# Four-layer recurrent stack: the convolution folded into Wp, the state space stage packed by batch pairs, its softplus moved to VectorE

### What is the reference?

```python
# layer 0, tanh RNN: h_t = tanh(x_t @ Wx + b + h_{t-1} @ Wh);  x1 = x + h
# layer 1, state space layer (N = 64 states, K = 4 taps, conv_w from cond)
x_pad = jnp.pad(x, ((0, 0), (K - 1, 0), (0, 0)))
conv = conv_b + sum((x_pad[:, k:k + L, :] * conv_w[k, 0] for k in range(K)))
proj = conv @ Wp + bp
B_t = jax.nn.softplus(proj[..., :N])
C_t = jnp.tanh(proj[..., N:])
u = x @ Ws + bs
A = -jax.nn.softplus(A_log)
dt = jax.nn.softplus(dt_log)
decay = 1.0 + dt * A
state = decay * state + dt * b_t * u_t      # one token, y_t = c_t * state
x2 = x1 + y @ Wo + bo
# layer 2, LSTM: A = x2_t @ Wx + b + h_{t-1} @ Wh, gates i, f, o, g;  x3 = x2 + h
# layer 3, a matrix per batch row: out = x3 + x3 @ (base + x_a @ x_b^T)
```

### What does the change do?

The four taps of the convolution are multiplied into Wp once (16 scaled copies of Wp blocks), and TensorE computes B and C directly from x1 as 16 accumulating products each; the convolution's bias goes through Wp once into the bias. The state space stage holds batches 0 and 1 on partitions 0 to 63 and batches 2 and 3 on partitions 64 to 127, with 64 columns. Its softplus polynomial (five coefficients after the leading one in place of seven) is evaluated on VectorE, spread over six steps in two places of each step. x1 is added in PSUM by a product with the identity, the output product uses a Wo padded to 128 rows, and ScalarE evacuates one block per step instead of four at once. The steps of the other work are moved. The preparation is adapted: loads of Wp, Ws and Wo come earlier, and the matrices of the last layer are built one in two steps.

```diff
-XT_STEP = 0
-OUT_STEPS = [1, 2, 6, 13]
...
+XT_STEP = 3
+OUT_STEPS = [4, 10, 11, 28]
+SSM_MMS = [("u", TAPS - 1, b) for b in range(KB)] + [(c, k, b) for c in "BC" for k in range(TAPS) for b in range(KB)]
+SSM_CUTS = [0, 8, 20, 32, 36]
+EXP_STEP = 2
+SERIES_STEP = 3
+CT_STEP = 5
+L0_STEP = 5
+X1_STEP = 5
+WO_STEP = 9
+X2_STEP = 10
+HOLD_STEPS = [29, 30, 31]
+HS = CT * NB // 2
+HT = HS // 2
+LOG1P = (1.9999999998028126, 0.66666679307440023, 0.39998690902876916, 0.28620722106320493, 0.21393250697162652, 0.24413067815745709)
 ARRIVE_STEP = 20
-L2_STEP = 14
-L2_MM = 4
-L2_ALL = GB * KB
+L2_STEP = 12
...
-                def convolve(b):
-
-                    pool.wait_ge(S["tap_ready"], TAPS * (b + 1))
-                    for k in range(1, TAPS):
-                        ins = Q.tensor_tensor(conv[:, b, :, :], conv[:, b, :, :], taps[k - 1][:, b, :, :], ALU.add)
-                        if k < TAPS - 1:
-                            step(ins)
-                    ins.then_inc(S["conv_ready"], 1)
...
-                    if w["mid"]:
-                        for b in range(KB):
-                            if s == CONV_STEPS[b]:
-                                convolve(b)
-                        if s == SSM_STEP + 3:
-                            pool.wait_ge(S["exp_ready"], 1)
-                            Q.tensor_scalar(den[:, :], ez[:, :], 2.0, None, ALU.add).then_inc(S["den_ready"], 1)
-                        if s == SSM_STEP + 4:
-                            pool.wait_ge(S["recip_ready"], len(RECIP_CUTS) - 1)
-                            step(Q.tensor_tensor(sr[:, :], ez[:, :], rden[:, :], ALU.mult))
-                            step(Q.tensor_tensor(qr[:, :], sr[:, :], sr[:, :], ALU.mult))
-                            step(Q.tensor_scalar(pol_a, qr[:, :], 1.0 / 15, None, ALU.mult))
-                        if s == SSM_STEP + 5:
-                            for c in (13, 11, 9, 7, 5):
-                                series(1.0 / c)
-                        if s == SSM_STEP + 6:
-                            pool.wait_ge(S["ssm_out"], 3)
-                            step(Q.tensor_scalar(drive[:, :], uu[:, :], spt[:, 1:2], None, ALU.mult))
-                            series(1.0 / 3)
-                            series(1.0, last=True)
-                            step(Q.tensor_scalar(pol_b, pol_a, 2.0, None, ALU.mult))
-                            step(Q.tensor_tensor(bt[:, :], pol_b, zmax[:, :], ALU.add))
-                            Q.tensor_tensor(drive[:, :], drive[:, :], bt[:, :], ALU.mult).then_inc(S["drive_ready"], 1)
-                        if s == SCAN_STEP:
-                            pool.wait_ge(S["scan_ready"], 1)
-                            Q.tensor_tensor(y[:, :], states[:, :, :].rearrange("p t n -> p (t n)"), ct[:, :], ALU.mult
-                                            ).then_inc(S["y_ready"], 1)
-                        if s == WO_STEP + 1:
-                            pool.wait_ge(S["wo_out"], KB)
-                            Q.tensor_tensor(x2[:, :, :, :], x2[:, :, :, :], x1T[1 - par][:, :, HALO:HALO + CT, :], ALU.add
-                                            ).then_inc(S["x2_ready"], 1)
...
-                def conv_taps(a, z):
-
...
+                        if WPK_STEP <= s < WPK_STEP + TAPS * KB // 2:
+                            if s == WPK_STEP:
+                                act.wait_ge(d_ssm, 16 * 4)
+                            for u in range(2 * (s - WPK_STEP), 2 * (s - WPK_STEP + 1)):
+                                k, b = u // KB, u % KB
+                                A.activation(wpk[:, k, b, :], wp[:, b, :], ACT.Copy, scale=condT[:, b, k:k + 1]).then_inc(wpk_ready, 1)
...
-                        if s == XT_STEP + 3:
+                        if s == XT_STEP + 1:
                             act.wait_ge(S["xT_mm"], 1)
                             A.activation(xT[1 - par].rearrange("p b t n -> p b n t"),
                                          psX[:, :].rearrange("p (b n t) -> p b n t", b=KB, n=NB),
                                          ACT.Identity).then_inc(S["xT_ready"], 1)
-                        if s == L0_STEP + KB:
-                            act.wait_ge(S["l0_mm"], 1)
...
+                        if L0_STEP < s <= L0_STEP + KB:
+                            m = s - L0_STEP - 1
+                            act.wait_ge(S["l0_mm"], m + 1)
+                            A.activation(xr[1 - par][:, m, :, :],
+                                         (psA, psX if known == 0 else psB)[m % 2][:, TOK * m:TOK * (m + 1)].rearrange("p (t n) -> p t n", n=NB),
+                                         ACT.Identity, bias=b_rsc[:, m:m + 1], scale=xscale_r[:, :]).then_inc(S["l0_ready"], 1)
                     if w["mid"]:
-                        if s < KB:
-                            conv_taps(TAPS * s, TAPS * (s + 1))
-                        if s == WO_STEP + 1:
-                            act.wait_ge(S["x2_ready"], 1)
+                        if s == EXP_STEP:
+                            act.wait_ge(S["b_mm"], 1)
+                            A.activation(zabs, psS[:, 0:HS], ACT.Abs, bias=b_BC[:, 0:1]).then_inc(S["act_done"], 1)
+                            act.wait_ge(S["act_done"], 1)
+                            A.activation(ez, zabs, ACT.Exp, scale=-1.0).then_inc(S["exp_ready"], 1)
+                        if s == EXP_STEP + 1:
+                            A.activation(zmax, psS[:, 0:HS], ACT.Relu, bias=b_BC[:, 0:1]).then_inc(S["exp_ready"], 1)
+                        if s == CT_STEP:
+                            act.wait_ge(S["c_mm"], 1)
+                            A.activation(ct, psB[:, 0:HS], ACT.Tanh, bias=b_BC[:, 1:2]).then_inc(S["ct_ready"], 1)
+                        if X2_STEP <= s < X2_STEP + 2:
+                            act.wait_ge(S["wo_mm"], 1)
+                            for b in range(2 * (s - X2_STEP), 2 * (s - X2_STEP + 1)):
+                                A.activation(x2[:, b, :, :], psX[:, TOK * b:TOK * (b + 1)].rearrange("p (t n) -> p t n", n=NB),
+                                             ACT.Identity, bias=b_out[:, b:b + 1]).then_inc(S["x2_ready"], 1)
+                        if s == X2_STEP + 2:
+                            act.wait_ge(S["x2_ready"], KB)
+                            if p["lstm"]:
+                                act.wait_ge(S_last["x3_ready"], len(PIECES))
                             A.activation(x2s[1 - par], x2[:, :, :, :], ACT.Copy, scale=2 * H_SCALE)
-                        if s == SSM_STEP + 3:
-                            act.wait_ge(S["ssm_mm"], 1)
...
+                        if L2_STEP < s <= L2_STEP + GB:
+                            u = s - L2_STEP - 1
+                            g, b = u // KB, u % KB
+                            h, hb = b // HB, b % HB
+                            act.wait_ge(S["l2_mm"], u + 1)
+                            A.activation(xl[1 - par][:, :, h * HG + g * HB + hb, :],
+                                         psI[b % 2][:, TOK * b:TOK * (b + 1)].rearrange("p (t n) -> p t n", n=NB), ACT.Identity,
+                                         bias=b_lsc[:, h, g, hb:hb + 1],
+                                         scale=xscale[:, g // (G - 1):g // (G - 1) + 1]).then_inc(S["l2_ready"], 1)
...
-                    if s == RECIP_STEP:
-                        if part == 0:
...
+                    if s == SERIES_STEP and part == 0:
+                        vec.wait_ge(S["exp_ready"], 1)
+                        m_den[0] = mark(V.tensor_scalar(den, ez, 2.0, None, ALU.add))
+                    if s == SERIES_STEP and part == 2:
+                        vec.wait_ge(S["vec_done"], m_den[0])
+                        mark(V.reciprocal(rden[:, 0:HT], den[:, 0:HT]))
+                    if s == SERIES_STEP + 1 and part == 0:
+                        m_den[0] = mark(V.reciprocal(rden[:, HT:HS], den[:, HT:HS]))
+                    if s == SERIES_STEP + 1 and part == 2:
+                        vec.wait_ge(S["vec_done"], m_den[0])
+                        at = mark(V.tensor_tensor(sr, ez, rden, ALU.mult))
+                        vec.wait_ge(S["vec_done"], at)
+                        m_q[0] = mark(V.tensor_tensor(qr, sr, sr, ALU.mult))
+                    if s == SERIES_STEP + 2 and part == 0:
+                        vec.wait_ge(S["vec_done"], m_q[0])
+                        m_p[0] = mark(V.tensor_scalar(pol_a, qr, LOG1P[5], None, ALU.mult))
+                    if s == SERIES_STEP + 2 and part == 2:
+                        series(pol_b, pol_a, LOG1P[4], qr)
+                        series(pol_a, pol_b, LOG1P[3], qr)
+                    if s == SERIES_STEP + 3 and part == 0:
+                        series(pol_b, pol_a, LOG1P[2], qr)
+                    if s == SERIES_STEP + 3 and part == 2:
+                        series(pol_a, pol_b, LOG1P[1], qr)
+                        series(pol_b, pol_a, LOG1P[0], sr)
+                    if s == SERIES_STEP + 4 and part == 0:
```

(143 more changed lines are left out.)

181 lines of the change are left out of this document (43 added, 138 removed).

### What does the profiler show before the change?

One profiled execution on the slowest core, in us unless ns is written; L12 is line 12 of the kernel. 1 busy time (PEld: TensorE's weight loads), 2 busy tenths in 40 slices (PEclk: granted clock), 3 DMA queues, 4 the chain that ended last, 5 costly groups with the idle time before them and its releaser, 6 DMA issues.

```text
span 4417.1 us, 252254 instructions
## 1 busy us (share of the span) xinstructions
PE 3655.3 (83%) x106672; PEld 2960.4 (67%) x106672; DVE 3634.3 (82%) x20882; ACT 1559.4 (35%) x6724; POOL 1291.6 (29%) x4519
## 2 busy tenths in 40 slices
PE   7888888888888888888888888888888888888775
PEld 4566667676667676666676666777666767666653
DVE  5588888888888888888888888888888888888766
ACT  4233333333333333333333333333333333333321
POOL 0223332233332223333233333232333222333311
PEclk9899999999999999999999999999999999999999
DMA  7100000000000000000000000000000000000000
GB/s 247 42 4 9 9 6 8 8 6 8 8 6 8 8 6 8 8 8 6 8 9 6 8 8 6 9 8 6 8 8 6 9 8 6 8 6 4 6 5 7
DMA packets 18979, 62.51 MB, mean 14 GB/s; under 512 B 3942, under 2 KB 4510, under 8 KB 14834
## 3 DMA queue, kind: packets, MB, share of 16 engines
q1 hardware_dynamic: 17612, 46.54, 3.3%
q10 hardware_dynamic: 294, 0.33, 0.0%
HBM read 38.34 MB, written 8.39 MB: 11 GB/s over the span
## 4 chain that ended last, share of the span: by engine, by line
DVE 40%; PE 33%; ACT 11%; POOL 8%; issue 7%; SPq 1%; DMA 1%; DVEq 0%; ACTq 0%; POOLq 0%
PE ps_lstm L968 30%; DVE lstm_sums L754 11%; DVE lstm_arg L760 7%; DVE lstm_h_scaled L783 4%; ACT lstm_gates_2c L521 4%; ACT lstm_tanh_c L526 3%; DVE lstm_gates_2c L771 3%; POOL stage L371 3%; DVE lstm_ig_fc L766 2%; DVE lstm_h_parts L791 2%; POOL stage L372 2%; DVE rnn_h_parts L857 2%; DVE lstm_h_parts L787 2%; DVE lstm_o_scaled L775 2%; DVE rnn_arg L821 2%
## 5 line engine op out<-in xcount | busy, mean ns | idle before, releaser
L968 PE MATMUL ps_lstm<-lstm_Wh_parts,lstm_h_parts 128*20 128x256 f16 x65472 | 2027.8, 276 | 638.1 <-DVE lstm_h_parts L791 633.2
L968 PEld LDWEIGHTS ps_lstm<-lstm_Wh_parts,lstm_h_parts 128*20 128x20 f16 x65472 | 1508.0, 92 | 1146.6 <-DVE lstm_h_parts L791 945.3
L521 ACT ACTIVATE lstm_gates_2c<-lstm_arg 128x32 f32<-128x32 f32 x2048 | 469.8, 229 | 1624.7 <-DVE lstm_arg L760 1623.8
L754 DVE STREAM_TRANSPOSE lstm_sums<-ps_lstm 128x256 f32<-128x256 f32 x2048 | 912.1, 445 | 137.1 <-PE ps_lstm L968 86.9
L344 POOL COPY lstm_sums<-lstm_in 128x32 f32<-128x32 f32 x2048 | 417.8, 213 | 1368.2 <-DVE lstm_arg L760 1354.5
L1007 PE MATMUL ps_rnn<-rnn_Wh_parts,rnn_h_parts 128*20 128x128 f16 x32736 | 646.7, 221 | 46.2 <-DVE rnn_h_parts L859 46.1
L760 DVE TENSOR_REDUCE lstm_arg<-lstm_sums 128x32 f32<-128x96 f32 x2048 | 536.0, 262 | 120.9 <-DVE lstm_sums L754 19.6
L1007 PEld LDWEIGHTS ps_rnn<-rnn_Wh_parts,rnn_h_parts 128*20 128x20 f16 x32736 | 550.9, 93 | 99.1 <-DVE rnn_h_parts L859 82.7
L526 ACT ACTIVATE lstm_tanh_c<-lstm_gates_2c 128x8 f32<-128x8 f32 x2048 | 413.2, 202 | 394.3 <-DVE lstm_gates_2c L771 384.4
L546 ACT ACTIVATE rnn_h<-rnn_arg 128x16 f32<-128x16 f32 x1024 | 221.2, 216 | 771.0 <-DVE rnn_arg L821 771.0
L857 DVE TENSOR_SCALAR rnn_h_parts<-rnn_h 128x16 f16<-128x16 f32 x1024 | 240.0, 234 | 292.1 <-ACT rnn_h L546 292.1
(11 more groups left out here) (176 smaller groups left out, 3390.3 us busy)
## 6 DMA issues: line engine op xcount, KB each, us to landing
layer_plus_2I<-in_L_cond_w SPq DMA_DIRECT2D x16, 1024.0 KB, 6.1
out<-out_rows SPq DMA_DIRECT2D x128, 64.0 KB, 1.9
x_rows<-in_x SPq DMA_DIRECT2D x31, 256.0 KB
lstm_Wx<-in_L_cond_Wh SPq DMA_DIRECT2D x1, 4096.0 KB, 19.2
lstm_Wx<-in_L_cond_Wx SPq DMA_DIRECT2D x1, 4096.0 KB, 14.2
layer_plus_2I<-in_L_cond_Wh SPq DMA_DIRECT2D x1, 1024.0 KB, 9.3
rnn_Wx<-in_L_cond_Wx SPq DMA_DIRECT2D x1, 1024.0 KB, 11.3
lstm_in<-in_L_cond_w SPq DMA_DIRECT2D x1, 1024.0 KB, 9.1
```

The lines of the kernel that those rows point to most:

```text
L521: A.activation(gate[h][:, 0:G, :].rearrange("p g q -> p (g q)"), arg[h][:, :, :].rearrange("p g n -> p (g n)"), ACT.Tanh, scale=gate_scale ...
L754: return mark(V.transpose(tr[h][s % 2][:, :, 0:QC], psL[h][:, 0:HW].rearrange("p (g c) -> p g c", c=QC)))
L968: ins = mm(psL[h][QC * j:QC * j + LO + NB, 0:HW], hls[:, k, :], whl[:, k, h, e, j, :], start=(k == 0 and e == 0), stop=(k == KB - 1 and e ...
```

### What were the times without the change?

| | before |
|---|---|
| median time of 3 runs | 4427.27 us (4425.87 to 4428.75) |
| profiled execution, its own time | 4419.02 us |
| its span | 4417.1 us |
| PE busy | 3655.3 us (83%) |
| DVE busy | 3634.3 us (82%) |
| ACT busy | 1559.4 us (35%) |
| POOL busy | 1291.6 us (29%) |
| chain that ended last, by engine | DVE 40%, PE 33%, ACT 11%, POOL 8%, issue 7% |

### What happened to the run time?

The edit saved 5.2% of the run time.

The kernel after takes 4198.8 us, median of 4 runs (4197.1 to 4203.4), against 4428.0 us before: ratio 0.9483, 95% interval 0.9466 to 0.9499, or 229 us less. The profiled executions have spans of 4417.1 and 4196.4 us, 220.7 us apart.

The account below looks back on a forecast made before the run. Bound: TensorE and VectorE handing one recurrent step to and fro, neither alone. Per chunk 10.65 us excess becomes 4.3 (1.0 matmuls, 2.3 VectorE, 1.0 boundary); 6.3 us in 31 chunks is 195 us, so 4232 us, range 4165 to 4340.

Parts of the forecast that it names:

- The step on the waits: Steps 0 to 14: removing TensorE's 2.16 us convolution wait and the 1.88 us scan wait, with slow products behind, removes the excess.
- The excess before: Steps 0 to 14 of a chunk, kernel before: 67.65 us against 15 x 3.80 = 57.0, so 10.65 us too much.
- The matmul term: TensorE's new half-size matmuls: 48 passes take 1.6 us, just above the step's slack; 1.0 us per chunk allowed for all.
- the way to a slower kernel: Half-size matmuls don't overlap: 144 passes at 0.136 us take 19.6 us, 13.6 stay; about 4620 us; slower 0.09.
- The VectorE term: About 17 small VectorE operations in steps 3 to 8 cost 4.0 us; the tanh wait hides 1.7, 2.3 stay.
- The boundary term: At the chunk's boundary, 1.0 us per chunk of excess stays.

### Why was the prediction right, and where its steps missed?

The prediction was 4232 us with a range of 4165 to 4340 us, faster with chance 0.88; the time is 4198.8 us, 229 us less instead of 195. A chunk is the work on 32 tokens, and it has 32 steps, 0 to 31; a step is timed from one tanh of the RNN to the next, takes 3.80 us where nothing disturbs it, and the times of steps below are means over 26 chunks.

The main cause is GpSimd's work for the state space layer leaving the recurrent loop, by two ways: nobody waits for it any more, and it no longer lengthens VectorE's instructions while it is executed. With the convolution's adds, most of the softplus chain and the x1 add taken away from GpSimd in the kernel before, and TensorE and ScalarE no longer waiting for them, it took 4219.9 us, 203 us less; with ScalarE's taps gone as well 4200.9 us, 222 us less.

**The step on the waits missed for the convolution and held in part for the scan.** The prediction took the excess for the cost of TensorE's wait of 2.16 us for the convolution and of the wait of 1.88 us around the late scan. With only the wait for the convolution removed, and taps and adds still executed as dead work, the kernel was 7 us faster. With the dead adds removed too, it was another 68 us faster. While GpSimd adds, VectorE's instructions with two tensor inputs mostly take 0.30 to 0.38 us instead of about 0.17, and end just behind an add; that lengthened steps 1 to 3 by 0.4 to 0.5 us each. GpSimd's copies for the recurrent step, which stand behind the adds, were not late: in that run VectorE waited 1.9 us in all for them. Twelve adds of that size put into the kernel after, with nobody waiting for them, cost 27 us. The sum was not hurt, since the prediction took the whole excess of the steps as removable, whatever its cause. For the scan both are at work: with the softplus chain cut short, 73 us in all, steps 9 and 10 fell by 0.40 and 0.53 us, where nobody waits for it, and step 11 by 1.3 us, where the scan does.

The Trainium skill, page "SBUF — State Buffer", section "Who interferes with whom", says that a VectorE instruction with two SBUF inputs contends with a GpSimd instruction that reads SBUF, that the later one blocks until the other is through, and that tensor_reduce does not contend on trn2. This trace agrees: in one step of the kernel before three adds end at 2051.87, 2052.40 and 2052.94 us and the three long VectorE instructions at 2051.90, 2052.43 and 2052.97, and a TENSOR_REDUCE between them took its usual 0.25 us.

**The excess before was overrated.** The prediction read 10.65 us above 15 times 3.80 in one chunk. The mean over 26 chunks is 66.04 - 57.0 = 9.0 us; the chunk that it read took 133 us where the mean is 131.5. It is one of only three of the 26 in which the clock was lowered in both step 5 and step 12, which took 5.34 and 5.06 us there instead of 4.75 and 4.15 on average: 1.5 of the 1.6 us.

**The matmul term, 1.0 us per chunk, held.** In the kernel after, steps 2, 3, 4 and 10, each just behind a step with new products, are above 3.80 by 0.08, 0.10, 0.40 and 0.43 us, together 1.0. The half-size products cost what they would if the two halves run side by side: 48 passes took 1.64 us, 34 ns each, against 1.6 us estimated. So the way to a slower kernel, 0.136 us for each pass, did not come about. Only the product with Wo is dearer, 16 passes in 2.00 us, 0.125 us each; its weights are 128 columns wide and not 64, so its two halves have no columns of their own. That this is the reason was not tested.

**The VectorE term, 2.3 us per chunk, was nearly all wrong.** The prediction let 17 small operations on VectorE cost 4.0 us, of which 1.7 would be hidden. The operations take what was estimated: by the trace's durations the 17 add up to 4.1 us. But steps 5 to 8, which hold 13 of them, take 3.81, 3.80, 3.91 and 3.92 us, 0.24 above four undisturbed steps. The prediction counted only the wait for the RNN's tanh as free, 0.29 us a step. The place between VectorE's first reduce and second transpose of a step was taken as fully exposed, and it is not. One of the series' operations in the kernel after, in the middle of a step, by VectorE's timeline:

```profile
2085.98 0.21 DVE L810 SCALAR_TENSOR_TENSOR stage<-stage 128x64 f32<-128x64 f32 x1
```

It stands in a step of 3.80 us, from 2084.14 to 2087.94 on TensorE. So VectorE has slack there; which wait absorbs it was not tested apart.

**The boundary term, 1.0 us, held by luck.** The prediction left 1.0 us per chunk at the start of the next one without giving a reason; step 0 is 0.95 us above 3.80 in the kernel after and was 0.44 above it before, and the last section says what it is. In all, steps 0 to 14 keep 59.3 - 57.0 = 2.3 us of excess where 4.3 were forecast, and the chunk gained 6.5 us where 6.3 were forecast. That these agree is luck: the excess before was 1.6 us too high and the cost of the new work 2.0 us too high, and the two errors cancelled. What is left of the difference lies outside the steady chunks, which the prediction did not look at: 14 us in the one chunk without the LSTM and 9 us at the end.

**The clock was a side effect.** Behind the long waits of the kernel before, TensorE's granted clock fell in some chunks to about half of full speed, 1.2 instead of 2.4 GHz. Stretches of one such chunk (us, PE, PEld, DVE, ACT and POOL busy with counts, granted clock, DMA), two behind such waits and one undisturbed:

```profile
2067.50:2071.40 3.90, 3.90 (x97) 3.06 (x96) 1.94 (x10) 0.45 (x2) 0.41 (x2) 0.56 0.01 2
...
2098.50:2102.00 3.50, 3.46 (x68) 2.19 (x72) 2.22 (x11) 1.84 (x6) 0.81 (x3) 0.53 0.02 5
2112.50:2116.30 3.80, 3.46 (x104) 2.96 (x104) 3.29 (x21) 1.47 (x6) 2.04 (x6) 1.00 0.23 56
```

It was lowered in step 5 in 9 of 26 chunks and in step 12 in 8; against the other chunks this cost 0.5 and 0.3 us per chunk on average, 25 us over 31 chunks, and in the kernel after it happened in neither step. Over the whole profile the mean granted clock rose from 0.983 to 0.995, and the busy time of the LSTM's products fell from 2027.8 to 1988.7 us, 39 us of the 221 between the two profiles. With only the softplus chain cut short the mean clock of four runs was 0.980 to 0.984, about as before (0.979 to 0.983), and the kernel still gained 73 us; so the clock is not the main cause.

### What carries over to other kernels?

Work on GpSimd that nobody waits for is not free beside a VectorE that is on the critical path: here twelve 128x128 adds per 131 us chunk cost 68 us of 4428 because small two-input VectorE instructions that met them took twice as long. So before a wait is blamed, look at the durations of the same instruction in steps with and without the other engine's work, and test by leaving the work in and taking away only the wait. And time all repetitions of a loop's step, not one of them, with the granted clock beside each: the mean of 26 chunks was 1.6 us of 10.65 away from the chunk that the forecast read, nearly all by the clock.

### What was not expected of the hardware?

In the kernel after, step 0 takes 3.88 us in odd chunks but 5.62 us on average in even ones, where the loop (two chunks long) begins again; before it was 3.87 and 4.61 us. The timeline of PE in one of them, with the products of the step:

```profile
2186.22 2.42 PE L987 MATMUL ps_lstm<-lstm_Wh_parts,lstm_h_parts 128*20 128x256 f16 x64 [1.98 <-issue]
```

TensorE was idle for 1.98 us with no other engine to wait for, and the products behind it took 2.42 instead of 1.93 us, at a granted clock of 0.67 in that stretch. The idle time, 1.9 to 2.3 us, stands at every turn; the lowered clock in 4 of the 13, which took 6.47 us for the step against 5.24 in the others. Over about 14 loop turns the extra 1.0 us against the kernel before is some 14 us given back. The kernel after has more TensorE instructions (111058 pairs of load and matmul against 106672), and whether that is what lengthens the turn was not tried.

An edit can change the clock in a step that it does not touch. Cutting the chain short that GpSimd executes in steps 8 to 11 lengthened step 5 from 4.75 to 5.55 us: with full clock the step took 4.24 us, as before, but the clock was lowered there in 23 of 26 chunks instead of 9. Removing the wait for the convolution did the same to step 12, 17 chunks instead of 8. The wait alone does not decide it: in the kernel before TensorE stood idle for 2.15 to 2.18 us ahead of step 5 in each of the 26 chunks, and the clock fell behind it in 9. What decides was not found. Differences of 10 to 25 us between such kernels can be this and not the edit.

Twelve adds cost 68 us in one kernel and 27 us in the other; VectorE's two-input instructions were longer by 75 and 32 us in all. What sets how many of them an add meets was not taken apart.
